# Cross-attention of a decoder layer: output projection as split products, pair by pair, in its own bank

**Trace summary.** The page is one execution under the profiler, slowest core; times in us unless marked ns, Lnnn a source line. Parts: engine busy times, 40 slices in busy tenths (PEclk is TensorE's granted clock), DMA queues, the critical chain, the costliest instruction groups (busy, mean ns, idle before and its releaser), DMA issues. The chain is left out here.

```text
span 2679.0 us, 61019 instructions
## 1 busy us (share of the span) xinstructions
PE 2382.6 (89%) x17865; PEld 1973.1 (74%) x17865; DVE 1817.7 (68%) x5239; ACT 1727.8 (64%) x4347; POOL 936.7 (35%) x983
## 2 busy tenths in 40 slices
PE   4888888885799999999999999999999379999991
PEld 3777777774677777777777777777776379999991
DVE  4766767665567666766677666766676268787776
ACT  3888888885466666666566656666566156676662
POOL 3454444444432233223332233223331134444434
PEclk8999999998899999999999999999999689999995
DMA  5644555453000000000000000000000166767766
GB/s 124 176 112 113 125 129 112 110 117 86 24 10 16 17 17 1 16 17 17 9 9 16 17 17 1 16 17 17 9 8 9 61 216 230 244 230 229 244 219 196
DMA packets 160229, 224.40 MB, mean 84 GB/s; under 512 B 33872, under 2 KB 127696, under 8 KB 159568
## 3 DMA queue, kind: packets, MB, share of 16 engines
q1 hardware_dynamic: 149040, 201.88, 26.8%
q0 software_dynamic: 9664, 20.53, 2.3%
q10 hardware_dynamic: 1376, 0.54, 0.1%
HBM read 140.15 MB, written 24.01 MB: 61 GB/s over the span
## 5 line engine op out<-in xcount | busy, mean ns | idle before, releaser
L1517 DVE CUSTOM_DVE_ANT_0 x_prob<-x_score,x_mask_add 128x512 f32<-128x512 f32 x512 | 348.1, 682 | 282.7 <-PE x_score L1748 226.7
L1320 ACT ACTIVATE x_prob<-x_prob,x_low 128x512 f32<-128x512 f32 x512 | 366.5, 718 | 199.4 <-DVE x_low L1517 195.6
L1326 ACT COPY x_pt<-x_ptb 128x512 f32<-128x512 f32 x512 | 272.9, 584 | 244.3 <-PE x_ptb L1760 243.4
L1241 POOL TENSOR_TENSOR x_k_lo<-x_whole,x_k_hi 128x512 fp32r<-128x512 f32 x128 | 165.9, 1296 | 413.7 <-ACT x_k_hi L1366 411.3
L1528 DVE TENSOR_SCALAR x_prob<-x_prob,x_rden 128x512 f32<-128x512 f32 x512 | 272.9, 574 | 0.6
L1760 PE MATMUL x_ptb<-ident,x_prob 128*128 128x128 f32 x2048 | 267.7, 274 | 2.6 <-PEq L1791 2.3
L484 ACT ACTIVATE prob<-prob,low 128x128 f32<-128x128 f32 (+1 forms) x512 | 233.5, 468 | 54.9 <-DVE low L727 53.8
L1777 PE MATMUL x_av<-x_pt,x_vx 128*64 128x256 f32 x2048 | 249.3, 385 | 0.8 <-ACT x_pt L1326 0.8
L1760 PEld LDWEIGHTS x_ptb<-ident,x_prob 128*128 128x128 f32 x2048 | 230.6, 141 | 14.3 <-issue 11.6
L1497 DVE COPY x_whole<-x_proj 128x512 f32<-128x512 f32 x192 | 130.8, 687 | 130.5 <-PE x_proj L1681 128.5
L1777 PEld LDWEIGHTS x_av<-x_pt,x_vx 128*64 128x64 f32 x2048 | 135.9, 136 | 100.1 <-issue 44.8
(11 more groups left out here) (276 smaller groups left out, 7246.7 us busy)
## 6 DMA issues: line engine op xcount, KB each, us to landing
w_s<-w SPq DMA_DIRECT2D x156, 512.0 KB
k_parts<-k_hi SPq DMA_DIRECT2D x128, 128.0 KB, 2.4
q_parts<-q_hi SPq DMA_DIRECT2D x128, 128.0 KB, 2.4
k_parts<-pos_parts SPq DMA_DIRECT2D x128, 64.0 KB, 2.4
k_parts<-k_lo SPq DMA_DIRECT2D x64, 128.0 KB, 2.4
q_parts<-q_lo SPq DMA_DIRECT2D x64, 128.0 KB, 2.4
w_s<-expert_rows SPq DMA_DIRECT2D x16, 512.0 KB, 4.7
b_s<-b SPq DMA_DIRECT2D x39, 128.0 KB
```

The lines of the kernel that those rows point to most:

```text
L1241: pool.tensor_tensor(part_of(n, q_lo, k_lo), whole_of(n), part_of(n, q_hi, k_hi).bitcast(F32), ALU.subtract).then_inc(low_ready.sem, 1)
L1320: nc.scalar.activation(slot, slot, ACT.Exp, bias=low[:, u:u + 1], scale=-1.0, accum_out=den[:, u:u + 1]).then_inc(exp_ready.sem, 1)
L1326: nc.scalar.copy(pt[:, u % PX_RING, :], ptb[u % 2][:, :]).then_inc(pt_taken[u % 2].sem, 1)
L1517: dve.tensor_tensor_reduce(prob[:, u % PROB_RING, :], score[u % 2][:, :], mask_add[:, :], -X_SCALE, 3.0e38, ALU.add, ALU.min, low[:, u:u + ...
```

**Timings so far.**

- time, median of 3 runs: 2685.38 us (2684.51 to 2691.44)
- the profiled execution: 2680.88 us, span 2679.0 us
- busy in the span: TensorE 2382.6 us (89%), VectorE 1817.7 (68%), ScalarE 1727.8 (64%), GpSimd 936.7 (35%)
- busy from 800 to 2000 us, all cross-attention: TensorE 1182.75 us, VectorE 825.20, ScalarE 759.67, GpSimd 351.55
- granted TensorE clock from 800 to 2000 us: 1.00

**Computes.**

```python
def _L0_xattn_ref(x, latents, mask, g1, b1, g2, b2, Wq, Wkv, Wout):
    xn, ln_lat = layer_norm(x, g1, b1), layer_norm(latents, g2, b2)
    q = ln_lat @ Wq                                            # 16 heads of 64
    k, v = jnp.split(jnp.concatenate([xn, ln_lat], axis=1) @ Wkv, 2, axis=-1)
    ...
    weight = softmax(where(full_mask, (q * scale) @ (k * scale).T, neg))
    out = (weight @ v).reshape(b, l, heads * dim_head)
    return out @ Wout                                          # (256 x 1024) @ (1024 x 256)
...
x = _layernorm(x + _L0_xattn_ref(ctx_1024, x, mask, ...))
x = _layernorm(x + _L0_ffn_ref(x, ...))                        # two of 8 experts for each token
```

**Modification.** The output projection no longer runs as one block of float32 products. As soon as a pair of heads has its values, ScalarE copies them twice (whole and high part), GpSimd subtracts to get the low part, and TensorE adds six float32r products into a bank of its own, `out_sum`, whose sum stays open over the pass. Groups 0 to 5 run in steps 8 to 18 of the pass, groups 6 and 7 in steps 0 and 1 of the next. To free the bank, the values have one bank instead of two. The output weights are split before the first pass, and their place then serves as part of the ring of probabilities. Fill 2 becomes a part of the value projection, and fill 3 is left empty. The matrices of the list counts become float32r without a low part (they hold zeros and ones).

```diff
-    V1 = (0, 1, 3, 4)
-    WOX, CT, LT, X2T, LOGITS, PREFIX = 2, 5, 6, 7, 9, 12
+    V1 = (0, 1, 2, 4)
+    NONE, CT, LT, X2T, LOGITS, PREFIX = 3, 5, 6, 7, 9, 12
...
-        av = [bank(f"av{i}") for i in range(2)]
+        av, out_sum = bank("av"), bank("out_sum")
...
+            def low_ox(b, m):                                  # GpSimd
+                pool.wait_ge(av_taken.sem, av_taken.at(b, m + 1))
+                pool.sem_inc(passed["pool"], 1)
+                pool.tensor_tensor(ox_lo[:, m % 2, :], ox[:, m % 2, :], ox_hi[:, m % 2, :].bitcast(F32),
+                                   ALU.subtract).then_inc(ox_ready.sem, 1)
...
             for n in range(3 * QUADS):
                 low_part(-1, n)
+                if n == 2:
+                    pool.wait_ge(weights_hi, N_WEIGHTS + 1)
+                    pool.tensor_tensor(wox_lo[:], wox[:], wox_hi[:].bitcast(F32), ALU.subtract).then_inc(weights_split, 1)
+            ox_over = {1: 2, 3: 3, 6: 4, 8: 5, 10: 6, 11: 7}
...
+                low_ox(b, 0)
                 next_tokens(b)
+                low_ox(b, 1)
                 for n in range(3 * QUADS):
                     low_part(b, n)
+                    if n in ox_over:
+                        low_ox(b, ox_over[n])
...
             def take_values(b, m):                             # ScalarE
-                if m == 0:
-                    filled(b, WOX)
                 act.wait_ge(av_done.sem, av_done.at(b, m + 1))
-                nc.scalar.copy(ox_t[:, m, :], av[m % 2][:, 0:S]).then_inc(av_taken[m % 2].sem, 1)
+                act.wait_ge(ox_ready.sem, ox_ready.at(b, m - 1))
+                act.wait_ge(out_done.sem, out_done.at(b, m - 1))
+                nc.scalar.copy(ox[:, m % 2, :], av[:, 0:S])
+                nc.scalar.copy(ox_hi[:, m % 2, :], av[:, 0:S]).then_inc(av_taken.sem, 1)
...
+            nc.scalar.copy(wox_hi[:], wox[:]).then_inc(weights_hi, 1)
+            for hi, whole_ in ((ox_hi, ox), (ox_lo, ox), (before_hi, before), (ones_hi, ones)):
+                nc.scalar.copy(hi[:], whole_[:])
...
             def residual_sum(b):                               # VectorE
                 dve.wait_ge(again_loaded.sem, again_loaded.at(b, 16))
-                filled(b, WOX)
-                ins = dve.tensor_tensor(x1_again[:], proj[WOX % 2][:, :].rearrange("p (c d) -> p c d", c=TC), x1_again[:], ALU.add)
+                dve.wait_ge(out_done.sem, out_done.at(b - 1, XC))
+                ins = dve.tensor_tensor(x1_again[:], out_sum[:, :].rearrange("p (c d) -> p c d", c=TC), x1_again[:], ALU.add)
...
-            def output(b):                                     # TensorE
-                bk_ = free(b, WOX)
-                for i in range(2):
-                    pe.wait_ge(av_taken[i].sem, av_taken[i].at(b - 1, XC // 2))
+            def output(b, m):
+                pe.wait_ge(ox_ready.sem, ox_ready.at(b, m + 1))
+                if m == 0:
+                    pe.wait_ge(residual_ready.sem, residual_ready.at(b, 1))
                 for c in range(TC):
-                    ins = project(bk_[:, c * D:(c + 1) * D], lambda k: ox_t[:, k, c * P:(c + 1) * P], lambda k: wox[:, k, :], XC)
-                full(ins)
+                    for i, j in ((0, 0), (0, 1), (1, 0)):
+                        ins = matmul(out_sum[:, c * D:(c + 1) * D], (ox_hi, ox_lo)[i][:, m % 2, c * P:(c + 1) * P],
+                                     (wox_hi, wox_lo)[j][:, m, :], start=(m + c + i + j == 0), stop=(m == XC - 1 and c == 1 and i == 1))
+                ins.then_inc(out_done.sem, 1)
...
-                matmul(bk_[:, 0:E], before[:], either[:, 0, :], start=True, stop=True)
+                matmul(bk_[:, 0:E], before_hi[:], either[:, 0, :], start=True, stop=True)
...
-                pe.wait_ge(av_taken[m % 2].sem, av_taken[m % 2].at(b, m // 2))
+                pe.wait_ge(av_taken.sem, av_taken.at(b, m))
...
-            after_ = {0: second[0], 1: output, 6: kq[0], 7: logits, 9: prefixes, 11: kq[5], 13: first[0], 15: first[1],
+            after_ = {0: second[0], 6: kq[0], 7: logits, 9: prefixes, 11: kq[5], 13: first[0], 15: first[1],
                       17: first[2]}
...
+                    if i == 0:
+                        output(b - 1, XC - 2)
+                    elif i >= 8 and i % 2 == 0:
+                        output(b, (i - 8) // 2)
                     if i >= 4 and i % 2 == 0:
                         values(b, (i - 4) // 2)
                     if i in after:
                         after[i](b)
+                    if i == 1:
+                        output(b - 1, XC - 1)
```

More of the change, by code:

```diff
@@ L1026, in cross_phase @@
         br_row = row[:, 2 * D:2 * D + E]
+        before_hi = sb("before_hi", [P, P], F32R)
+        ones_hi = sb("ones_hi", [P, P], F32R)
         before = sb("before", [P, P])
@@ L1057, in cross_phase @@
         k_lo = sb("k_lo", [P, XC, N_KEYS], F32R)
-        prob = sb("prob", [P, PROB_RING, N_KEYS])
+        first_probs = wox[:].rearrange("p (u m) n -> p u (m n)", m=N_KEYS // D)
+        more_probs = sb("more_probs", [P, PROB_RING - XC * D // N_KEYS, N_KEYS])
         low = sb("low", [P, UNITS])
@@ L1061, in cross_phase @@
         rden = sb("rden", [P, UNITS])
-        ox_t = sb("ox_t", [P, XC, S])
+        ox = sb("ox", [P, 2, S])
+        ox_hi = sb("ox_hi", [P, 2, S], F32R)
+        ox_lo = sb("ox_lo", [P, 2, S], F32R)
+        wox_hi = sb("wox_hi", [P, XC, D], F32R)
+        wox_lo = sb("wox_lo", [P, XC, D], F32R)
         x1_again = sb("x1_again", [P, TC, D])
@@ L1079, in cross_phase @@
         chosen = sb("chosen", [P, TC, TOP, E])
-        either = sb("either", [P, TC, E])
+        either = sb("either", [P, TC, E], F32R)
         place = sb("place", [P, TC, E])
@@ L1127, in cross_phase @@
         av_done = signal("av_done", XC)
-        av_taken = [signal(f"av_taken{i}", XC // 2) for i in range(2)]
+        av_taken, ox_ready, out_done = signal("av_taken", XC), signal("ox_ready", XC), signal("out_done", XC)
         route_steps, margin_steps = signal("route_steps", 14), signal("margin_steps", 1)
@@ L1137, in cross_phase @@
         weights = [(wkv_hi[:, k, :], wkv_s[:, k, :]) for k in range(KC)] + [(wq_hi[:], wq_s)]
+        N_WEIGHTS = len(weights)
         weights_lo = [wkv_lo[:, k, :] for k in range(KC)] + [wq_lo[:]]
@@ L1142, in whole_of, with prob_slot @@
             return whole[:, n % WHOLES, :].rearrange("p (i s) -> p i s", i=2)
+        def prob_slot(u):
+            n, first = u % PROB_RING, XC * D // N_KEYS
+            return first_probs[:, n, :] if n < first else more_probs[:, n - first, :]
         def part_of(n, q, k):
@@ L1199, in _ @@
             pool.memset(mask_add[:], 0.0).then_inc(consts, 1)
-            pool.memset(ox_t[:], 0.0).then_inc(consts, 1)
+            pool.memset(ox[:], 0.0).then_inc(consts, 1)
             pool.iota(expert_i[:], pattern=[[1, E]], base=0, channel_multiplier=0).then_inc(consts, 1)
@@ L1266, in scatter @@
                     entry_i[:, n * ENTRY:(n + 1) * ENTRY], None).then_inc(scattered.sem, 16)
-            for s in (scatter_over, token_steps):
+            for s in (scatter_over, token_steps, ox_ready):
                 pool.sem_inc(s.sem, s.per)
@@ L1295, in _ @@
             next_tokens(B - 1)
+            for m in range(3):
+                low_ox(B - 1, m)
             slots_known(B - 1)
@@ L1298, in _ @@
                 scatter(n)
+                low_ox(B - 1, 3 + n)
+            low_ox(B - 1, XC - 1)
             list_extended(B - 1)
@@ L1318, in exps @@
                 act.wait_ge(score_taken.sem, score_taken.at(b, u + 1))
-                slot = prob[:, u % PROB_RING, :]
+                slot = prob_slot(u)
                 nc.scalar.activation(slot, slot, ACT.Exp, bias=low[:, u:u + 1], scale=-1.0,
@@ L1378, in v_part @@
                 return lambda b: take_v(b, fills[n], n, half)
-            for s in (exp_ready, margin_tanh_ready, *pt_taken, *av_taken):
+            for s in (exp_ready, margin_tanh_ready, *pt_taken, av_taken):
                 act.sem_inc(s.sem, s.per)
@@ L1476, in residual_sum @@
                 dve.wait_ge(again_loaded.sem, again_loaded.at(b, 16))
-                filled(b, WOX)
-                ins = dve.tensor_tensor(x1_again[:], proj[WOX % 2][:, :].rearrange("p (c d) -> p c d", c=TC), x1_again[:], ALU.add)
+                dve.wait_ge(out_done.sem, out_done.at(b - 1, XC))
+                ins = dve.tensor_tensor(x1_again[:], out_sum[:, :].rearrange("p (c d) -> p c d", c=TC), x1_again[:], ALU.add)
                 ins.then_inc(residual_ready.sem, 1)
                 dve.wait_ge(residual_ready.sem, residual_ready.at(b, 1))
-                dve.sem_inc(proj_taken[WOX % 2].sem, 1)
                 stats(b, LN_X2, [x1_again[:, c, :] for c in range(TC)])
@@ L1502, in take_v @@
                 dve.wait_ge(av_done.sem, av_done.at(*last))
-                taken(dve.tensor_copy(vx[:, n, 512 * half:512 * (half + 1)], proj[f % 2][:, :]), f)
```

(51 more changed lines are left out.)

**Predicted.** TensorE, busy 1182.75 of 1200 us mid cross-attention, sets the pace. Terms of -4 us over fifteen passes, -3 for the last pass, -5 at the end and +2 in the prologue sum near -10 us: 2675 us, range 2655 to 2697.

**After the run.** The edit hardly moved the run time (-0.33%).

The kernel with the change takes 2676.97 us (median of 9 runs, 2672.62 to 2680.57) against 2686.2 us (9 runs): a ratio of 0.9967, 95% interval 0.9956 to 0.9977. That is 9 us, and none of it lies in the ordinary passes.

What follows compares the result with a forecast made beforehand.

Steps and rivals of the forecast that it cites:

- the last pass: Final pass of the cross-attention: with few projections to fill, it keeps some 3 us of the gain.
- the end: End of the phase: the lone 7.14 us block becomes one group behind two copies and a subtraction, some 5 us less.
- fifteen passes: Ordinary passes: -4.75 + 5.0 us less about half a microsecond each, near -0.3 us, or -4 us over fifteen.
- the prologue: Before the first scores: GpSimd splits the output weights, 5.2 us, of which 2 us was counted as added time.
- The gain ahead in the pass: Where the block stood: VectorE's chain moves forward by its idle 4.75 us, no more, and two of eight groups are hidden.
- The cost further on: Later in the pass, where TensorE binds: six groups cost 5.0 us, less about half a microsecond for the list counts.
- TensorE's work alone: Per pass: the 7.17 us projection block becomes eight groups of 6.6 us, gaining 0.5 us, the list counts perhaps as much.
- The rival: Subtractions on GpSimd and copies on ScalarE delay softmax about 1.5 us in each of sixteen passes, near 2700 us; slower: 0.22.

**Why the prediction was right, and where its terms were off.**

**The main cause.** A pass handles one batch, in steps of one head. The change takes 0.95 us of work for a pass from TensorE (85.24 to 84.29 us busy) and a pass does not get shorter: 86.46 us became 86.61 us, because TensorE's idle time grew from 1.23 to 2.31 us. The block of the output projection had stood where VectorE does the input statistics and normalisations, and covered them. Taken out of there, it leaves VectorE's chain as the limit of steps 2 to 6, and its products return in steps 8 to 18, where TensorE is the limit. Four runs show it. Twelve products with a zero operand, added in step 1, cost nothing (a pass of 86.62 us); the same twelve in step 12 cost 1.43 us (88.04 us), in one run each. All 48 split products put back into one block in step 1, without the low parts' values, brought the pass to 84.49 us and the time to 2653.88 us. And the added subtractions on GpSimd and copies on ScalarE, taken away, left the pass at 86.60 us. So the gain of 9 us does not come from the fifteen ordinary passes, which together cost about 2 us. It comes from the last pass (-3.7 us in the profiled executions) and from the end of the phase behind it (-5.2 us).

**The time.** 2675 us was predicted with a range from 2655 to 2697, and 2676.97 us was measured. The direction, faster, was right; the ratio of 0.9967 lies just past the 0.3% that the chances were asked about, and its interval (0.9956 to 0.9977) reaches to both sides of that. That the total came out so near is in part luck. The forecast of -10 us was made of -4 for fifteen passes, -3 for the last pass, -5 for the end and +2 for the prologue. The profiled executions show about +2, -3.7, -5.2 and, with the clock in the same course (see the prologue below), -0.3. The last two gains were right; the passes had the wrong sign, and the prologue missed the other way.

**The gain ahead in the pass: -4.75 us predicted, -4.3 measured.** The sum took VectorE's idle time of 4.75 us behind the block as the most that its chain can move forward, and called the two groups of products that stay in that stretch hidden. It moved almost so far: from the scores of step 0 to those of step 6 TensorE took 27.86 us before (1234.82 to 1262.68) and takes 23.53 us (1236.85 to 1260.38), and VectorE no longer idles there. What failed is the step that called both groups hidden. The one in step 0 is not: it stands in front of a value projection that VectorE takes in order ahead of its statistics, and VectorE waited 0.67 us for it.

**The cost further on: 5.0 us less half a microsecond predicted, 4.47 measured.** The rest of the pass grew from 58.61 to 63.08 us. In the run with the block, which has the cheaper list counts but no group in these steps, it took 58.04 us. So the counts gave back 0.57 us, and the six groups cost 5.04 us, or 0.84 each: the 0.83 us for a group, from the spacing of like products, was right. TensorE's work alone, forecast to fall by 0.5 us for the projection and as much for the counts, fell by 0.95. Together the two parts gave +0.14 us for a pass instead of -0.3, and over fifteen passes about +2 us instead of -4.

**The last pass and the end: -3 and -5 us predicted, -3.7 and -5.2 measured.** The last pass has few projections to fill, so it was granted 3 us. Its steps 0 to 6 went from 27.23 to 21.58 us, and the way from there to the last products of the values from 39.33 to 41.32. From these products to the transposes of the normalised rows the kernel took 13.97 us and takes 8.77, because one group behind two copies and a subtraction replaced a lone block of 7.14 us.

**The prologue: +2 us predicted, about -0.3 measured at the same course of the clock.** The split of the output weights takes 4.62 us on GpSimd, near the 5.2 us of the estimate, but TensorE did not wait for it: VectorE waited once, 1.00 us, for a slot that GpSimd was late with. The first scores came 36.23 us after the first transposes before the change, 35.97 and 35.84 in two runs that have the changed prologue, and 36.51 in the run with the block, which leaves the split out. The mistake was to book a delay of GpSimd as a delay of TensorE without a wait that shows it. The 34.40 us of the changed kernel's profiled execution go with a clock that rose earlier, and the first pass then lost what this had gained (see the end of this document).

**The rival was not there.** The strongest way to a slower kernel was the added work on ScalarE and GpSimd holding up the softmax chain by 1.5 us for a pass. It does lengthen VectorE's work, by 2.9 us for a pass, but not on the path: without it the pass is as long.

**What to carry to other kernels.**

A block on the busiest engine can be worth its place: before it is spread or moved, look at what the other engines do while it runs, and at how long they idle right behind it, since the pass gained no more than that there (4.3 us where VectorE had idled 4.75). A filler of known length, put into one step after another, shows cheaply which steps the engine limits: here 1.43 us of products cost nothing in step 1 and all of their time in step 12. Cutting the work of an operation and moving it are two changes: the run with the new products in the old place took 2653.88 us, 23 us less than the one with both, though it left out the low parts' values and the split of the weights. And a total that comes out right proves little of its terms: here the fifteen passes, forecast to gain 4 us, cost about 2.

**What the runs showed of the hardware that was not expected.**

The granted clock of TensorE in the prologue, by windows (columns as above, the clock is the third number from the end), before, then after, then in the run without GpSimd's subtractions and ScalarE's second copies, whose prologue is that of the changed kernel:

```profile
685.00:689.00 4.00, 2.86 (x13) 2.60 (x13) 0.69 (x1) 0.41 (x1) 1.08 (x1) 0.50 0.00 0
689.00:695.00 6.00, 5.01 (x25) 4.83 (x26) 1.38 (x2) 1.18 (x3) 2.55 (x2) 0.66 0.00 0
```

```profile
686.00:690.40 4.40, 2.93 (x12) 2.66 (x13) 0.69 (x1) 0.68 (x3) 1.52 (x2) 0.55 0.00 0
690.40:694.50 4.10, 3.11 (x25) 2.94 (x25) 1.38 (x2) 1.10 (x3) 2.14 (x2) 1.00 0.00 0
713.00:717.00 4.00, 2.45 (x17) 1.46 (x17) 2.14 (x6) 1.52 (x4) 0.92 (x1) 1.00 0.00 0
717.00:721.00 4.00, 4.00 (x15) 3.24 (x14) 1.93 (x7) 0.73 (x2) 0.00 (x0) 0.57 0.02 4
```

```profile
684.07:695.80 11.73, 4.89 (x21) 4.23 (x21) 7.15 (x4) 6.82 (x12) 5.94 (x2) 0.50 0.15 46
695.80:701.80 6.00, 5.01 (x27) 4.83 (x28) 1.38 (x2) 1.45 (x3) 2.54 (x2) 0.71 0.00 0
```

Before, the first projections ran at 1.2 GHz (0.50) and the clock rose to 2.4 GHz inside the second window, 16 us after the first transposes at 677.27 us; after, it rose 11 us after them, at about 690 us. In front of them the changed kernel has four float32 products that clear the new bank, 2.04 us at 673.08 us, where TensorE had nothing to do before. They do not account for the earlier rise: the third kernel has them too, and there the clock rose after 15 us. Of the five kernels that have them it rose after 11 us in two and after about 15 to 17 in three. In both of the former it fell again in the first pass, here from 717 to 721 us (0.57) with TensorE busy throughout, behind a stretch in which it was busy for 2.45 of 4.00 us; steps 0 to 6 of that pass then took 25.11 us instead of 23.52. So the 1.5 us that the early rise gained were lost again, and what decides between the two courses stays open. The Trainium skill says on the page "TensorE: Matmul & The Clock Gate", section "What's actually happening", that the default state is the throttled one and activity releases it; the rise in the prologue agrees with that (0.50, then 1.00, behind 20 us and more without work), and the fall in the first pass is not explained by it.

VectorE's busy time for a pass rose from 59.48 to 62.35 us with the same 172 instructions, and fell to 59.43 us when GpSimd's subtractions and ScalarE's second copies were taken out. The rise goes with the subtractions: from 800 to 2000 us of the changed kernel, the instructions of VectorE that run beside one of them are together 2.45 us longer for a pass than the same instructions with GpSimd idle, and those that run beside one of the copies alone are not longer. The Trainium skill's page "GPSIMD Engine Reference", section "Specifications", says that GpSimd shares its SBUF interfaces with VectorE and that they contend where VectorE's instruction is in a two-port mode or has two inputs in SBUF; the 2.45 us agree with the sharing, and which instructions are of those kinds the trace does not show.
